# Attention's filler table changed, with some fillers writing into the first product's PSUM banks

## The edit

A star on a filler puts its result in a bank of `p_up` in place of one of `p_gap`. It must stand in place 1. TensorE then waits until the step's Gelu has read that bank (banks 0 and 1 with the first half, 2 and 3 with the second), and the next `up` waits (L1424) until VectorE has read all results that were put there. The new table has stars, up to four banks of them in a step, and gives nearly all fillers other places; the fillers themselves are the same. Three lists of steps at which transfers and GpSimd's rotary additions are placed change with it.

```diff
@@ -44,46 +44,46 @@
 ROW_GROUPS = P // PE_ROWS
 QK = (0, 2, 1, 3)
 GAPS = 2
-ROTATE_AT = (5, 6, 5, 6)
-ROPE_AT = (5, 6, 6, 6)
+ROTATE_AT = (5, 4, 6, 4)
+ROPE_AT = (5, 4, 6, 6)
 SUMS_AT = (6, 2)
-R_STORE_AT = (7, 2)
+R_STORE_AT = (7, 3)
 R_LOAD_AT = (7, 3)
 Y_AT = 7
 N_PAIRS = (2, 4, 8, 8)
 PLAN = (
-    (("sc:0", "pv0 t1:0"),
-     ("t1:1 t1:2", "sc:1 t1:3 t1:4"),
-     ("", "sc:2 t1:5 t1:6"),
-     ("r1 sc:3", ""),
-     ("t1:7 qk:0", "pv1 qk:2"),
-     ("v:0", "qk:1 qk:3"),
-     ("o t0:0", "r0"),
-     ("v:1 t0:1", "")),
-    (("sc:0 sc:1", ""),
-     ("sc:2 sc:3 sc:4", ""),
-     ("sc:5 pv0 r1", "t1:0 v:1"),
-     ("sc:6", ""),
-     ("sc:7 t1:1 qk:0 pv1", "qk:2"),
-     ("qk:1 qk:3", "o t0:0"),
-     ("t0:1 t0:2", ""),
-     ("r0 v:0 t0:3", "")),
-    (("sc:0 sc:1", "pv0 v:1 sc:2"),
+    (("sc:0", "sc:1* sc:2* pv0"),
      ("", "sc:3"),
-     ("t1:0 t1:1 t1:2 t1:3 r1", "sc:4"),
-     ("sc:5", ""),
-     ("sc:6", "sc:7"),
-     ("qk:0 pv1 qk:2 v:0", "t0:0 qk:1"),
-     ("t0:1", "t0:2 qk:3"),
-     ("t0:3 t0:4", "r0 o t0:5")),
-    (("sc:0", "pv0 v:0 v:1 t1:0 t1:1"),
-     ("t1:2", "sc:1"),
-     ("r1 t1:3", ""),
-     ("qk:0 t1:4", ""),
-     ("t1:5", "pv1 qk:2"),
-     ("t0:0 o t0:1 qk:1 t0:2", "qk:3"),
-     ("t0:3 t0:4", "r0 t0:5"),
-     ("t0:6 t0:7", "")),
+     ("t1:0 t1:1", ""),
+     ("r1", "t1:2* t1:3 t1:4"),
+     ("", "t1:5 t1:6* qk:0 qk:2 qk:1"),
+     ("", "t1:7 qk:3"),
+     ("pv1", "r0* v:0 v:1"),
+     ("", "t0:0 o* t0:1")),
+    (("", "sc:0 pv0* sc:1 sc:2* sc:3"),
+     ("t1:0", "sc:4"),
+     ("", "sc:5* r1 sc:6* sc:7"),
+     ("t1:1 qk:0", ""),
+     ("qk:2 qk:1", "qk:3"),
+     ("pv1 t0:0 o t0:1 t0:2", ""),
+     ("t0:3", "v:1"),
+     ("r0 v:0", "")),
+    (("sc:0", "sc:1 sc:2* pv0* sc:3"),
+     ("", "sc:4"),
+     ("", "sc:5"),
+     ("", "sc:6"),
+     ("r1 t1:0 t1:1", "sc:7 v:1* qk:0 t1:2"),
+     ("t1:3 qk:2", "qk:1 pv1* qk:3"),
+     ("t0:0", "o t0:1* t0:2 r0"),
+     ("t0:3 v:0 t0:4 t0:5", "")),
+    (("sc:0", "pv0 v:0 v:1* t1:0 t1:1"),
+     ("t1:2", "sc:1* t1:3 qk:0"),
+     ("t1:4", ""),
+     ("r1 qk:2", ""),
+     ("t1:5", "qk:1"),
+     ("", "pv1 t0:0 t0:1 t0:2 t0:3 qk:3 t0:4"),
+     ("t0:5 t0:6", "t0:7"),
+     ("r0", "o")),
 )
 S, SD = 8, 16
 E, I = 16, 64
```

## What the kernel has to compute

```python
qkv = x @ w_qkv;  q, k = rope(q), rope(k)
scores = einsum('bhid,bhjd->bhij', q, k) * scale
combined = concat([scores, kerple], over heads)      # 32 values for each (i, j)
refined = gelu(combined @ w1 + b1) @ w2 + b2         # 16 values for each (i, j)
scores = where(causal, scores + kerple + refined, -inf)
out = einsum('bhij,bhjd->bhid', softmax(scores), v)
return out.reshape(...) @ w_o
```

## Baseline

| | before |
|---|---|
| time, median of 3 runs | 1930.69 us (1919.68 to 1932.3) |
| profiled execution, its own time | 1939.73 us |
| profiled execution, span | 1937.9 us |
| mean granted TensorE clock | 0.931 |
| TensorE matmul busy | 1650.8 us (85% of the span), 23504 instructions |
| VectorE busy | 1144.8 us (59%) |
| ScalarE busy | 1058.5 us (55%) |
| GpSimd busy | 520.3 us (27%) |
| chain that ended last, TensorE's share | 51% |

### Profiler output for the unedited kernel

How to read it: one execution, slowest core, us unless ns; L and a number is a source line. 1 busy time by engine, 2 the same in 40 slices (tenths; PEclk the granted TensorE clock), 3 DMA queues, 4 the chain that set the end, 5 groups by cost and what they waited for, 6 DMA issues and landing times.

```text
span 1937.9 us, 57352 instructions
## 1 busy us (share of the span) xinstructions
PE 1650.8 (85%) x23504; PEld 921.5 (48%) x23504; DVE 1144.8 (59%) x2646; ACT 1058.5 (55%) x1967; POOL 520.3 (27%) x410
## 2 busy tenths in 40 slices
PE   2435998898658999999899889999999999998997
PEld 1211222223245456556645655664565566456545
DVE  5862445444236666666666666666666666666654
ACT  1214778788215565456556555655654555565564
POOL 0100000000123342343334234333433432352330
PEclk8556999999768999999999999999999999999999
DMA  2013333333245545554654555365455546545551
GB/s 68 32 41 99 117 119 110 131 116 126 90 134 160 183 125 155 172 174 116 175 178 130 147 180 172 114 180 180 128 157 170 168 115 182 177 130 140 185 154 28
DMA packets 244846, 264.55 MB, mean 137 GB/s; under 512 B 116352, under 2 KB 191744, under 8 KB 244480
## 3 DMA queue, kind: packets, MB, share of 16 engines
q1 hardware_dynamic: 244608, 261.14, 44.7%
HBM read 134.98 MB, written 92.54 MB: 117 GB/s over the span
## 4 chain that ended last, share of the span: by engine, by line
PE 51%; ACT 9%; DVE 6%; issue 4%; DMA 2%; POOL 1%; SPq 1%; DVEq 0%; ACTq 0%; POOLq 0%
PE p_up L1432 13%; PE p_gap L1345 9%; PE p_gap L1368 6%; PE p_gap L1386 6%; PE p_gap L1329 5%; PE p_down L1411 5%; ACT hid L1156 4%; ACT pr L1145 4%; PE p_gap L1443 3%; DVE std L1178 3%; PE p_gap L1398 2%; ACT L1156 2%; DVE pT L1235 1%; DMA rsb<-r_scratch 1%; DVE pr L1260 1%
## 5 line engine op out<-in xcount | busy, mean ns | idle before, releaser
L1156 ACT ACTIVATE hid<-p_up,cols 128x160 f32<-128x160 f32 (+31 forms) x512 | 331.1, 697 | 464.5 <-PE p_up L1432 463.7
L1121 POOL TENSOR_TENSOR pr<-xa,ker_mask 128x32 f32<-128x32 f32 (+31 forms) x256 | 333.8, 1316 | 439.2 <-DMA xa<-s_scratch 326.6
L1145 ACT ACTIVATE pr<-pr,nmx 128x80 f32<-128x80 f32 (+31 forms) x512 | 256.3, 502 | 97.0 <-DVE nmx L1260 96.9
L559 ACT ACTIVATE e_hid<-e_phid,b1c 128x1024 f32<-128x1024 f32 x256 | 265.9, 1114 | 70.8 <-PE e_phid L651 70.8
L1178 DVE TENSOR_SCALAR std<-p_gap 128x512 f32<-128x512 f32 (+1 forms) x352 | 210.5, 637 | 155.1 <-PE p_gap L1345 154.3
L1235 DVE COPY pT<-p_gap 128x512 f32<-128x512 f32 x320 | 214.4, 687 | 97.1 <-PE p_gap L1368 93.8
L1345 PE MATMUL p_gap<-kk,raw 64*128 64x384 f32 (+3 forms) x1024 | 233.0, 486 | 45.0 <-DVE std L1178 22.4
L1368 PE MATMUL p_gap<-a_ident,pr 128*128 128x128 f32 x1280 | 196.2, 284 | 25.6 <-DVE std L1178 13.9
L1260 DVE CUSTOM_DVE_ANT_0 pr<-p_down,pr 128x80 f32<-128x80 f32 (+31 forms) x512 | 199.3, 426 | 28.8 <-PE p_down L1411 25.5
L1432 PE MATMUL p_up<-ker_rows,w_up 32*64 32x16 f32 (+31 forms) x4096 | 182.2, 412 | 30.8 <-ACT hid L1156 30.6
L1368 PEld LDWEIGHTS p_gap<-a_ident,pr 128*128 128x128 f32 x1280 | 141.9, 143 | 119.9 <-issue 63.8
(11 more groups left out here) (98 smaller groups left out, 1605.3 us busy)
## 6 DMA issues: line engine op xcount, KB each, us to landing
s_scratch<-std SPq DMA_DIRECT2D x112, 512.0 KB, 3.8
gs<-gT_scratch SPq DMA_DIRECT2D x128, 256.0 KB
rot<-raw_sin SPq DMA_DIRECT2D x256, 128.0 KB, 2.5
s_scratch<-std SPq DMA_DIRECT2D x64, 384.0 KB, 3.5
rsb<-r_scratch SPq DMA_DIRECT2D x128, 128.0 KB, 3.3
xa<-s_scratch SPq DMA_DIRECT2D x8, 512.0 KB, 5.5
xa<-s_scratch SPq DMA_DIRECT2D x8, 496.0 KB, 4.4
xa<-s_scratch SPq DMA_DIRECT2D x8, 480.0 KB, 4.5
```

Of the source, the lines that this page charges most:

```text
L559: nc.scalar.activation(hid[:, j % AB], p_hid[:, j % HB], ACT.Gelu, bias=b1c[:, ep:ep + 1])\
L1121: nc.gpsimd.tensor_tensor(pr[:, 2 * s:2 * s + 2, w], xa[:, s % RING, :, wx], ker_mask[:, :, wx], ALU.add)\
L1145: nc.scalar.activation(pr[:, t, keys(ib, t)], pr[:, t, keys(ib, t)], ACT.Exp, scale=-1.0, bias=nmx[:, t:t + 1], accum_out=sums[:, t:t + 1] ...
L1156: nc.scalar.activation(hid[:, t // 2 % 2, two, 0:n_keys], p_up[:, two, 0:n_keys], ACT.Gelu, bias=cols[:, 3:4]).then_inc(gelu_done, 1)
```

## Measured

Faster: a run takes 2.6% less time than it did.

| | before | after |
|---|---|---|
| time, median of 4 runs each | 1929.17 us (1919.68 to 1932.3) | 1877.22 us (1872.8 to 1882.98) |
| ratio to before, 95% interval | 1 | 0.974 (0.9693 to 0.9788) |
| profiled execution, its own time / span | 1939.73 / 1937.9 us | 1882.98 / 1881.1 us |
| TensorE busy | 1650.8 us (85%) | 1615.9 us (86%) |
| VectorE busy | 1144.8 us | 1146.4 us |

A forecast was written before the change was run, and what follows sets the result against it. The prediction took TensorE to bound attention. It summed 43 us from the ring of two plus 7 us of Gelu waits minus 5 us for borrowed-bank reads to 45 us, giving 1886 us, between 1856 and 1921.

The forecast's parts named there:

- the Gelu waits: First product's waits for the Gelus in attention, 25.9 us; 7 us of them were expected to go.
- The ring of two, idle time and hidden time: Fillers sharing two banks in attention: 48 us idle plus 38 us hidden in busy time; half, about 43 us, to go.
- The guess of 0.5 us hidden in each stretched pair: Score product's weight loads wait for a score read 77 times, at 0.5 us each about 38 us.
- The reason for the two durations: Score pairs: 1.13 us if both halves find banks free together, 1.72 us behind 0.85 us idle if the second waits.
- The wait for the borrowed banks' reads: First product must wait until VectorE has read the borrowed banks: 5 us net cost, most borrowed fillers being followed by another.
- Places and banks: Attention: 17 fillers a batch leave the ring and other scores spread, one a step in block three; 43 us together.
- The other side, 1965 us: Late reads of borrowed value products or outputs cost 1 us in 64 steps, 30 us recovered; slower by over 1%: 0.09.

## Review

### Why the prediction was right, and where its terms were off

The measured time, 1877 us against 1929 (ratio 0.974, 0.9693 to 0.9788), lies in the range of 1856 to 1921 us: 45 us expected, 52 measured. The main cause is the one it named. All fillers took turns in two PSUM banks (the ring), and a score pair takes both; TensorE waited until VectorE had read them. With 17 fillers a batch in the idle banks of the first product, most of that wait is gone. Shown: the same new table with no filler in those banks takes 1970 us, so the borrowed banks are worth 92 us there (87 by the ratios), and without them the new places cost 35 us. That the sum came so close is in part luck: the gain at the ring was put too low by some 16 us or more, and the Gelu waits, put at 7 us less, came out 14 us more.

- **The ring of two, idle time and hidden time.** It said that 48 us of named idle time and 38 us hidden in stretched score pairs hang on the ring, and that half, 43 us, would go. The mechanism is right, the size too small. TensorE's idle time behind score reads fell from 42.9 to 5.5 us over the run, 37 us by itself. The score product's busy time fell from 233.0 to 204.6 us, 28 of the 34 us that TensorE's busy time fell in attention; some 7 of the 28 are the clock's. The guess of 0.5 us hidden in each stretched pair fits the timeline (1.72 us recorded against 1.13). But not all of them went: of 64 pairs of 512 columns 32 were stretched before and 24 still are; part of the gain is that a pair in borrowed banks now runs beside the half that was held back.
- **The reason for the two durations.** The two halves of a pair use different rows of the array. Side by side they take 1.13 us for four instructions of 512 columns; with the second half held back, 1.72 us. The Trainium skill, in "TensorE: Matmul & The Clock Gate", section "Part 3: Packing small matmuls — row/col tiling", says that matmuls in different row groups run at the same time; the trace agrees with 1.13 against 1.72 us. The Trainium skill, in "PSUM — Partial Sum Buffer", section "PSUM bank collisions raise a hardware error", says that two row tiles must not write one bank at once, and a pair here takes two banks; no run here shows what one bank would do.
- **The Gelu waits.** It took 7 us off them. This step failed: they rose, from 30.6 us to 44.8 us over the run. The first product's own waits are 33.2 of that; in the last three blocks they fell from 28.2 to 20.8 us, and in the first they rose from 2.5 to 12.4 us. The new table leaves little work between two first products there: 8.6 us stand ahead of the third step's, where it has a single score pair. The other 11.6 us are a wait that borrowing adds, for a Gelu that has not yet read the bank (9.5 us ahead of score pairs, 1.7 of value products, 0.4 of a sum row).
- **The wait for the borrowed banks' reads.** It put 5 us on it, since most of the borrowing fillers have another behind them; the first product waited 4.5 us for VectorE (1.9 + 1.4 + 0.9 + 0.3). The size and the reason hold, and the reason weighs more than it said. Moving three borrowed banks a batch from a score pair with another filler behind it to the one that ends the step cost 46 us. In the traces 27 us of the 40 between the two kernels are that very wait; the rest comes from two score pairs that now follow each other in the ring.
- **The clock.** It had no term for it. TensorE stood at the lower of its two levels for 58 us of attention before and for 34 us with the change. That is about 12 us of busy time, by an estimate, and whether the change causes it is open.
- **Places and banks.** It took the spread of the scores (one a step in the third block) and the borrowed banks as gains that add. They don't. The new places without borrowed banks: 1970 us. 17 borrowed banks in the old places: 2044 us. Both: 1877 us. The new table puts score pairs one behind another behind the second product, which costs time without borrowed banks, and every place that borrows ends with a filler that stays in the ring. The spread of the third block's scores was not tried by itself.
- **The other side, 1965 us.** It was to come from the first product waiting 1 us in each of 64 steps, for the read of a borrowed value product or output. That did not happen with the change. The old table with 17 borrowed banks waits in that way, 62 us in 43 waits of 1.4 us, but for the reads of borrowed score pairs.

Blocks can't be priced one by one either. By the traces the second block gave 4.2 us of the 7.2 us a batch; put alone into the old table it brought 10 us in all instead of 34. VectorE then read the first borrowed value product 4.8 to 7.0 us into the block instead of 3.2, mainly since GpSimd was still busy with additions that the old first block leaves late.

### What to carry to other kernels

Borrow an idle buffer for a result whose read is covered by the work behind it, and not for the last one before the owner needs it back: here moving three such results a batch to that position left 9 us of a gain of 52, two thirds of the loss as the owner's wait. Look also at what the owner's reader does just then; behind the Gelu's table load and eight exponentials a borrowed bank came up to 2.6 us late. And test an order and a resource together: each part alone, in the form tried, was slower here (1970 and 2044 us against about 1930), so neither would have been kept in a search that changes one at a time. Last, an engine's busy time can hide waits: with the same table and no borrowed banks, the score product alone was busy 49 us longer for the same instructions, and only some 9 of these were the clock's.

### What the runs showed of the hardware that was not expected

With ten borrowed banks in the old table the output product comes behind 2.56 us of idle time in one batch, and in that batch it takes 3.38 us instead of the 2.05 us that 23 of the 32 output products take before the change. The granted clock says why (stretch, its length, busy us and count of five engines from TensorE on, then the granted clock, DMA share, GB/s):

```profile
974.00:976.70 2.70, 0.19 (x11) 0.00 (x0) 1.70 (x6) 2.67 (x7) 0.00 (x0) 0.90 0.85 202
976.70:980.00 3.30, 3.25 (x17) 3.25 (x18) 0.00 (x0) 0.53 (x2) 1.59 (x2) 0.56 0.23 77
980.00:983.00 3.00, 2.96 (x62) 1.98 (x60) 1.77 (x5) 1.21 (x2) 2.13 (x2) 1.00 0.01 3
```

In the 3.30 us behind the gap TensorE was granted 0.56, close to its lower level, 1.2 of 2.4 GHz, and then the full clock again. Not each gap does it: in another batch the same product behind 2.12 us of idle time ran at 1.00 and took 2.05 us. In four of the eight batches it took 3.0 us or more. None of the 32 output products before the change, of which all but the last had no wait ahead of them, took more than 2.05 us. So a wait of 1.9 to 2.6 us can be followed by 1.0 to 1.4 us more of busy time, where no wait is named. It is not the only thing that goes with the lower level: before the change TensorE was granted 0.50 for the 10.20 us from 772.30 us on, in which it was busy for 9.41 us, and in the 17 us ahead of it no wait was over 0.8 us.
